# The third mixture of experts of a four-layer fusion kernel, rewritten as one unrolled pipeline on half tiles

## The chip, the cores and the metric

The kernel runs on one core of one Trainium2 chip. The metric is the device time of one execution in microseconds (us). The engines are TensorE (PE, its weight loads PEld), VectorE (DVE), ScalarE (ACT), GpSimd (POOL) and SyncE (SP), each with a queue of its own that runs in order; they wait for each other on semaphores.

## The reference

An image tokenizer (Fourier layers) gives 64 tokens for each of 64 sequences, 32 text tokens are appended, and then `h` of shape 64 x 96 x 64 goes through four layers of attention and feed-forward, each added to its normalised input's residual: `h = h + f(layernorm(h))`. The change touches the feed-forward part of the third layer alone:

```python
def _shared_mlp(x, W1, b1, W2, b2, W3, b3):      # 64 -> 64 -> 128 -> 64
    h = relu(x @ W1 + b1); h = relu(h @ W2 + b2); return h @ W3 + b3
def _experts_mlp(x, eW1, eb1, eW2, eb2, eW3, eb3):   # 4 experts, 64 -> 128 -> 64 -> 64
    h = relu(einsum('baf,efh->ebah', x, eW1) + eb1); h = relu(einsum('ebah,ehg->ebag', h, eW2) + eb2)
    return moveaxis(einsum('ebag,ego->ebao', h, eW3) + eb3, 0, -1)
gates = softmax(x @ gW + gb); topv, topi = top_k(gates, 2); topw = softmax(topv)
return shared + sum(take_along_axis(all_out, topi) * topw)
```

All experts are computed for all tokens; a token's share is zero for the two experts it does not choose. Everything is float32.

## The kernel before, in words

`H` (96 tokens on the partitions, 64 sequences, 64 features) stays in SBUF through all stages. `early_fusion_kernel` builds nine stages one after the other. Each stage is a `Stage` with blocks of its own: at its end all engines meet and its semaphores are cleared. The stage of the change is `build_mlp2` (line 1870), between the Gauss attention and the difference attention. It works on groups of G = 4 sequences (TG = 384 token columns), NG = 16 groups.

One turn of its loop (a hardware loop, `Fori`, on each of TensorE, ScalarE and VectorE) does the five expert units of group n (`units`) and, between them, the norm and the routing of group n + 1 (`front`). A unit, padded so that all five look alike (65 x 128, 128 x 128, 128 x 64), is on TensorE: first layer into H1 (line 1926, its bias as a 65th row of x), second layer into H2 (line 1933), `pick`, a matmul of a 5 x 128 selector with the turned shares, which lays one expert's share over 128 partitions (line 1936), and four outputs of 64 columns summed over the experts in bank Y (line 1942). ScalarE evicts with relu (lines 1984, 1990), VectorE multiplies by the share (line 2030). At the end four matmuls add the output biases, weighted by the shares (line 1948), and VectorE adds Y to H (line 2037).

The front: the norm's moments on VectorE for 4 sequences (`Norm.steps`, lines 122 to 132), a square root on ScalarE (line 160), four transposes (line 151), the logits (line 1247), softmax, the two best and their softmax in some twenty small VectorE operations (`Router`, lines 1206 to 1242) with two exponentials on ScalarE (line 1216), four transposes of the shares (line 1254) and their copy (line 1261). The shares of group n + 1 must be there before its units' `pick`. Where each step stands in the queues is set by the tuples of line 1901:

```python
pe_at, act_at, dve_at = (3, 4), (1, 3, 4, 5), (0, 0, 1, 3, 4, 4, 4)
```

The first and second mixtures (`build_routed_mlp`, line 1264) are written without loops, with row tiles of 64 (line 1394) and column tiles of 64 (line 1406), and a norm of 16 sequences at a time; the change does not touch them.

## Time and profile before

| | us |
|---|---|
| median of 3 runs | 10159.71 (10135.25 to 10166.75) |
| profiled execution | 10141.19 |
| its span | 10139.4 |
| PE busy | 9356.4 (92%) |
| DVE busy | 5123.8 (51%) |
| ACT busy | 4450.6 (44%) |

The span is the time from the first to the last recorded instruction. Busy times are over all nine stages, so a stage must be read from its own stretch. A f32 matmul has two records in the trace, a transpose one; each has a weight load beside it. Records of TensorE overlap, so a group's mean is longer than the distance from one record to the next. The granted clock is a share of 2.4 GHz: 0.50 is the lower of its two levels, 1.2 GHz.

### The profile page before, as it was taken

How to read it: one execution, taken by the hardware profiler on the slowest of the kernel's cores; microseconds unless marked ns; L12 is line 12 of the kernel's file. 1: busy time of each engine (PE TensorE's matmuls, PEld its weight loads, DVE VectorE, ACT ScalarE, POOL GpSimd, SP SyncE). 2: the span in 40 equal slices, each digit the busy share in tenths (PEclk: the TensorE clock that was granted, in tenths of full speed). 3: DMA queues.
4: the chain of work that ended last, by engine and by line, in shares of the span. 5: the costliest groups of instructions: out<-in, count | busy, mean ns of one | idle time of the engine just before them, and what ended most of it. 6: DMA issues, size and time to landing. Idle time of an engine off the chain costs nothing. (4 is left out here: it accounts for less than half of the span.)

```text
span 10139.4 us, 170416 instructions
## 1 busy us (share of the span) xinstructions
PE 9356.4 (92%) x62970; PEld 5509.0 (54%) x62970; DVE 5123.8 (51%) x13083; ACT 4450.6 (44%) x8833; POOL 1283.0 (13%) x1700
## 2 busy tenths in 40 slices
PE   6988999999999898667889876999999999999998
PEld 4554555555444464334655564566666666666665
DVE  1232222222333465444322596777777777777764
ACT  2222222222223475434533463555555555555554
POOL 1111111111000124111000021111111111111110
PEclk7788999998999999578965687999999999999998
DMA  6667897797856204011000002434434444434442
GB/s 169 171 190 202 215 246 210 206 257 192 205 146 166 72 2 97 13 36 28 2 4 0 3 7 80 116 105 112 110 105 111 109 107 112 109 105 111 109 112 66
DMA packets 782942, 1144.90 MB, mean 113 GB/s; under 512 B 132452, under 2 KB 557700, under 8 KB 758314
## 3 DMA queue, kind: packets, MB, share of 16 engines
q1 hardware_dynamic: 731082, 956.13, 38.0%
q0 software_dynamic: 51072, 178.29, 4.8%
q8 instruction: 492, 8.06, 0.3%
q14 instruction: 296, 2.42, 0.1%
HBM read 783.54 MB, written 199.49 MB: 97 GB/s over the span
## 5 line engine op out<-in xcount | busy, mean ns | idle before, releaser
L2618 PE MATMUL pk_kv<-pk_wt,pk_table 128*128 128x384 f32 x8192 | 2978.6, 485 | 0.0
L3011 DVE SCALAR_TENSOR_TENSOR pk_wt<-pk_sc,pk_ex 128x768 f32<-128x768 f32 x2048 | 1954.8, 955 | 1092.4 <-ACT pk_ex L2784 1078.3
L2784 ACT ACTIVATE pk_ex<-pk_sc,pk_shift 128x768 f32<-128x768 f32 x2048 | 1835.1, 900 | 1098.6 <-PE pk_sc L2606 1098.6
L2618 PEld LDWEIGHTS pk_kv<-pk_wt,pk_table 128*128 128x128 f32 x8192 | 1493.1, 189 | 686.1
L657 ACT ACTIVATE ft_vtmp<-ft_pa,ft_conv_b 128x512 f32<-128x512 f32 x512 | 352.2, 688 | 1936.7 <-PE ft_pa L545 1936.7
L538 PE MATMUL ft_pa<-ft_img,ft_conv_w 96*32 96x504 f32 (+1 forms) x9216 | 1121.0, 622 | 1.8 <-DMA ft_img<-ft_acts_scratch 1.8
L2606 PE MATMUL pk_sc<-pk_stack,pk_sel 96*128 96x384 bf16 x4096 | 1008.0, 327 | 2.0 <-DVE pk_wt L3011 1.3
L769 DVE SCALAR_TENSOR_TENSOR ft_anew<-ft_vtmp 128x512 f32<-128x512 f32 x512 | 354.4, 692 | 864.8 <-ACT ft_vtmp L657 836.8
L2606 PEld LDWEIGHTS pk_sc<-pk_stack,pk_sel 96*128 96x128 bf16 x4096 | 376.3, 99 | 577.5 <-issue 313.3
L538 PEld LDWEIGHTS ft_pa<-ft_img,ft_conv_w 96*32 96x32 f32 x9216 | 269.2, 113 | 618.9 <-issue 546.4
L545 PE MATMUL ft_pa<-ft_inv_w,ft_zt 128*128 128x256 f32 x2048 | 600.6, 418 | 0.0
L545 PEld LDWEIGHTS ft_pa<-ft_inv_w,ft_zt 128*128 128x128 f32 x2048 | 368.0, 200 | 271.3 <-issue 178.8
L756 DVE COPY ft_zt<-ft_pb 128x512 f32<-128x512 f32 x256 | 177.0, 691 | 612.3 <-PE ft_pb L520 612.3
L2554 POOL TENSOR_TENSOR pk_p<-pk_p,pk_sums 96x768 f32<-96x768 f32 x64 | 93.8, 1466 | 2747.0 <-DVE pk_sums L3034 2747.0
L1464 ACT ACTIVATE f_hw<-f_hb,f_b 128x384 f32<-128x384 f32 x512 | 273.4, 576 | 231.1 <-PE f_hb L1394 229.0
L490 PEld LDWEIGHTS ft_pz<-ft_fall,ft_wall 64*64 64x64 f32 x3840 | 263.1, 218 | 136.3 <-issue 117.3
L392 POOL DMA_DIRECT2D ft_lines_scratch<-ft_y x200 | 108.3, 542 | 1739.8 <-DVE ft_y L722 1730.7
L490 PE MATMUL ft_pz<-ft_fall,ft_wall 64*64 64x32 f32 x3840 | 290.9, 306 | 0.2 <-ACT ft_fall L641 0.2
L1394 PE MATMUL f_hb<-f_xt,f_w 64*128 64x192 f32 x2048 | 257.7, 369 | 22.2 <-ACT f_hw L1464 22.1
L2361 DVE TENSOR_TENSOR a_far<-a_qk 128x1536 f32<-128x1536 f32 x160 | 275.3, 1748 | 0.2
L632 ACT ACTIVATE ft_xt<-ft_pb 128x512 f32<-128x512 f32 x400 | 235.5, 590 | 78.1 <-PE ft_pb L460 78.1
L460 PE MATMUL ft_pb<-ft_ident,ft_anew 128*128 128x128 f32 x1568 | 250.8, 285 | 0.0
(474 smaller groups left out, 12937.2 us busy)
## 6 DMA issues: line engine op xcount, KB each, us to landing
ft_img<-ft_acts_scratch SPq DMA_DIRECT2D x1152, 256.0 KB
pk_table<-in_pk_table_dram SPq DMA_DIRECT2D x128, 2048.0 KB, 8.5
pk_stack<-pk_piece SPq DMA_DIRECT2D x3072, 48.0 KB, 2.2
ft_acts_scratch<-ft_anew POOLq DMA_DIRECT2D x192, 512.0 KB, 7.2
ft_img<-in_x_dram SPq DMA_DIRECT2D x128, 432.0 KB
ft_lines_scratch<-ft_y POOLq DMA_DIRECT2D x200, 256.0 KB, 6.3
ft_y<-ft_lines_scratch SPq DMA_DIRECT2D x400, 128.0 KB, 6.5
f_share<-f_share_scratch SPq DMA_DIRECT2D x32, 768.0 KB, 7.9
```

Source lines behind the costliest of these rows:

```text
L490: mm = pe.matmul(banks[mh][rows, 32 * j:32 * j + 32], wall[rows, :, 16 * q + j], fall[rows, 32 * u:32 * u + 32, 16 * q + j], start=True, s ...
L538: pe.matmul(out[:, :, to], conv_w[:, l - 1, dx, :], img[:, B % RING, s, :, fr], start=(dx == 1), stop=False, skip_group_check=True)
L545: mm = pe.matmul(pa[B % 2][:, 256 * k:256 * k + 256], zt[:, m % 2, 2 * b + k, :], inv_w[:], start=False, stop=True, skip_group_check=True)
L657: act.activation(vtmp[:, B % 2], pa[B % 2][:], ACT.Identity, bias=conv_b[:, l:l + 1]).then_inc(v_ready, 1)
L769: dve.scalar_tensor_tensor(anew[:, 512 * b:512 * b + 512], v, 0.01, v, ALU.mult, ALU.max).then_inc(a_ready, 1)
L1394: mm = pe.matmul(HB[q % 2][:, h, 0:2 * T], w1[p, expert_block(q), :], xt[p, n % RING].rearrange("p j t -> p (j t)"), start=True, stop=True)
L1464: act.activation(hw[:, q % 4].rearrange("p (h t) -> p h t", h=2), HB[q % 2][:, :, 0:2 * T], ACT.Relu, bias=b1[:, expert_block(q):expert_bl ...
L2361: dve.tensor_tensor(far[:, i % 2, h], *sides(i, h), ALU.max).then_inc(far_ready["D"], 1)
L2606: mm = pe.matmul(SC[g % 2][:, k, 0:TG], sel[:, k, :], stack[:, u, c, :], start=True, stop=True)
L2618: mm = pe.matmul(KV[u][:, 0:TG], table[:, u, 2 * c + k, :], wt[:, g % 3, k, :], start=(c == 0 and k == 0), stop=(c == STEPS - 1 and k == 1))
L2784: act.activation(ex[:, g % 2], SC[g % 2][:, :, 0:TG], ACT.Exp, bias=shift[:]).then_inc(ex_ready, 1)
L3011: dve.scalar_tensor_tensor(wt[:, g % 3], SC[g % 2][:, :, 0:TG], 0.0, ex[:, g % 2], ALU.is_ge, ALU.mult).then_inc(wt_ready, 1)
```

## The change

The stage is written anew, unrolled over n = 0 to 16: turn n holds the first part of group n and the last part of group n - 1.

- The four experts go in two pairs, FIRST and SECOND, and the shared one by itself (SHARED), with no padding. The first layer of a pair is two matmuls on the row halves of the array (x is turned twice over, into rows 0 to 63 and 64 to 127), the second layer two matmuls on its column halves into one bank H2. Biases are added by ScalarE's relu.
- Outputs are token-major, [96 tokens, 4 sequences x 2 experts x 64], a bank P for each pair. VectorE multiplies them by the shares (`weigh`) and sums them (`add`). `pick` and the products before the output are gone. The shared output and the bias term (one matmul with a block-diagonal 20 x 256 b3) go into bank SH.
- The shares are turned with one transpose for all 4 sequences instead of four.
- The norm is made for 16 sequences at once (`normalise`, four times in the stage), in steps between the routing of the groups. The square root comes four times instead of 16.
- There are 11 constants instead of 8; VectorE starts the first norm before they are in.

In the diff parts of other lines are left out, among them most of the removed ones, which are printed above, and the layout of the constants.

```diff
-    UNITS, X = 5, 4
+    X, Q = 4, 4
+    PAD, MARK = -1e30, -3e38
+    W = X + 8
...
-        misc, Y, H1, H2, CB = psum[0], psum[1], psum[2:4], psum[4:6], psum[6:8]
-        norm = Norm(ctx, nc, "f2n")
-        route = Router(ctx, nc, "f2r", X)
...
+        H1, H2, P, SH, misc, turn_bank = psum[0:2], psum[2], psum[3:5], psum[5], psum[6], psum[7]
...
+        st, xc, sq = sb("st", [T, 4, Q * G]), sb("xc", [T, Q * G, E]), sb("sq", [T, Q * G, E])
+        xn, xt = sb("xn", [T, 2, Q * G, 2, E]), sb("xt", [128, 2, TG])
+        r1, r2 = sb("r1", [128, 5, TG]), sb("r2", [128, 3, TG])
+        tmp, acc = sb("tmp", [T, 2, G, 2, E]), sb("acc", [T, G, E])
+        val, mark = sb("val", [T, G, W]), sb("mark", [T, G, W])
+        top8, find = sb("top8", [T, G, 8]), sb("find", [T, G, 8])
...
-        pe_at, act_at, dve_at = (3, 4), (1, 3, 4, 5), (0, 0, 1, 3, 4, 4, 4)
...
+            def turn(m):
+                pe.wait_ge(xn_ready, m // Q + 1)
+                if m >= 1:
+                    pe.wait_ge(logits_read, m)
+                for s in range(G):
+                    mm = pe.transpose(misc[:, T * s:T * s + T],
+                                      xn[:, m // Q % 2, G * (m % Q) + s].rearrange("t i e -> t (i e)"), ident[0:T, 0:T])
+                mm.then_inc(turned, 1)
+            def logits(m):
+                pe.wait_ge(xt_ready, m + 1)
+                for s in range(G):
+                    mm = pe.matmul(misc[0:T, TG + X * s:TG + X * s + X], xt[0:64, m % 2, T * s:T * s + T], gate[:],
+                                   start=True, stop=True)
+                mm.then_inc(logits_done, 1)
+            def hidden(n, p):
+                pe.wait_ge(xt_ready, n + 1)
+                if n + p >= 1:
+                    pe.wait_ge(r1_ready, 5 * n + 3 * p)
+                for i in range(2):
+                    rows = slice(64 * i, 64 * i + 64)
+                    mm = pe.matmul(H1[i][:, 0:TG], w1[rows, 1 + p, :], xt[rows, n % 2, :], start=True, stop=True)
+                mm.then_inc(h1_done, 1)
+            def hidden_shared(n):
+                pe.wait_ge(r1_ready, 5 * n + 1)
+                pe.matmul(H1[0][0:64, 0:TG], w1[0:64, 0, 0:64], xt[0:64, n % 2, :], start=True, stop=True).then_inc(h1_done, 1)
+            def second(n, k):
+                if 3 * n + k >= 1:
+                    pe.wait_ge(r2_ready, 3 * n + k)
+                pe.wait_ge(r1_ready, 5 * n + (2, 3, 5)[k])
+                if k == SHARED:
+                    mm = pe.matmul(H2[:, 0:TG], w2s[:], r1[0:64, 4, :], start=True, stop=True)
+                else:
+                    for i in range(2):
+                        mm = pe.matmul(H2[64 * i:64 * i + 64, 0:TG], w2p[:, k + i, :], r1[:, k + i, :], start=True, stop=True,
+                                       skip_group_check=True)
+                mm.then_inc(h2_done, 1)
+            def out(n, k):
+                pe.wait_ge(r2_ready, 3 * n + k + 1)
+                if n >= 1:
+                    if k == SHARED:
+                        pe.wait_ge(shared_read, n)
+                    else:
+                        pe.wait_ge(prod_ready, 2 * (n - 1) + k // 2 + 1)
+                for s in range(G):
+                    if k == SHARED:
+                        mm = pe.matmul(SH[0:T, E * s:E * s + E], r2[:, k, T * s:T * s + T], w3s[:], start=(s == 0), stop=False,
+                                       skip_group_check=True)
+                    else:
+                        mm = pe.matmul(P[k // 2][0:T, 128 * s:128 * s + 128], r2[:, k, T * s:T * s + T], w3p[:, k // 2, :],
+                                       start=True, stop=True)
+                mm.then_inc(out_done, 1)
+            def turn_shares(n):
+                pe.wait_ge(comb_ready, n + 1)
+                if n >= 1:
+                    pe.wait_ge(combt_ready, n)
+                pe.transpose(turn_bank[0:G * (X + 1), 0:T], comb[:, n % 2].rearrange("t s x -> t (s x)"), ident[0:T, 0:T]
+                             ).then_inc(comb_turned, 1)
+            def bias(n):
+                pe.wait_ge(combt_ready, n + 1)
+                pe.matmul(SH[0:T, 0:G * E], combt[:, n % 2, :], b3[:], start=False, stop=True, skip_group_check=True
+                          ).then_inc(shared_done, 1)
             pe.wait_ge(consts_in, 16 * len(consts))
...
+            turn(0)
+            logits(0)
+            for n in range(NG + 1):
+                now, last = live(n), live(n - 1)
+                if now:
+                    hidden(n, 0)
+                if last:
+                    second(n - 1, SECOND)
+                    out(n - 1, FIRST)
+                if now:
+                    hidden_shared(n)
+                if live(n + 1):
+                    turn(n + 1)
+                if now:
+                    second(n, FIRST)
+                if last:
+                    out(n - 1, SHARED)
+                    turn_shares(n - 1)
+                if now:
+                    hidden(n, 1)
+                if live(n + 1):
+                    logits(n + 1)
+                if last:
+                    out(n - 1, SECOND)
+                if now:
+                    second(n, SHARED)
+                if last:
+                    bias(n - 1)
 
...
+            deviation(0)
...
+            keep_turned(0)
+            for n in range(NG + 1):
+                now, last = live(n), live(n - 1)
+                if now:
+                    relu(n, 0)
+                    exponential(2 * n + 1)
+                if last:
+                    relu_second(n - 1, SECOND)
+                if now:
+                    relu_shared(n)
+                if live(n + 1):
+                    keep_turned(n + 1)
+                if now:
+                    relu_second(n, FIRST)
+                if last:
+                    keep_shares(n - 1)
+                if now:
+                    relu(n, 1)
+                    exponential(2 * n + 2)
+                    relu_second(n, SHARED)
+                if n % Q == 1 and n // Q + 1 < NG // Q:
+                    deviation(n // Q + 1)
 
...
+            def normalise(c):
+                x = H[:, Q * G * c:Q * G * (c + 1), :]
+                chain(dve.tensor_reduce(st[:, 0], x, AX.X, ALU.add))
+                chain(dve.tensor_scalar(st[:, 0], st[:, 0], 1.0 / E, None, ALU.mult))
+                yield
+                chain(dve.tensor_tensor(xc[:], x, over(st[:, 0], E), ALU.subtract))
+                yield
+                chain(dve.tensor_tensor(sq[:], xc[:], xc[:], ALU.mult))
+                yield
+                chain(dve.tensor_reduce(st[:, 1], sq[:], AX.X, ALU.add))
+                dve.tensor_scalar(st[:, 2], st[:, 1], 1.0 / E, EPS, ALU.mult, ALU.add).then_inc(var_ready, 1)
+                yield
+                dve.wait_ge(std_ready, c + 1)
+                chain(dve.reciprocal(st[:, 1], st[:, 3]))
+                if c >= 2:
+                    dve.wait_ge(turned, Q * (c - 1))
+                for i in range(2):
+                    e = dve.tensor_tensor(xn[:, c % 2, :, i, :], xc[:], over(st[:, 1], E), ALU.mult)
+                e.then_inc(xn_ready, 1)
+                dve.wait_ge(xn_ready, c + 1)
+                yield
+            def scores(m):
+                dve.wait_ge(logits_done, m + 1)
+                if m >= 1:
+                    dve.wait_ge(comb_ready, m)
+                src = misc[0:T, TG:TG + G * X].rearrange("t (s x) -> t s x", s=G)
+                dve.tensor_tensor(ex[:], src, gate_b[:].unsqueeze(1).to_broadcast([T, G, X]), ALU.add).then_inc(logits_read, 1)
+                dve.wait_ge(logits_read, m + 1)
+                chain(dve.tensor_reduce(small[:, 0], ex[:], AX.X, ALU.max))
+                dve.tensor_tensor(ex[:], ex[:], over(small[:, 0], X), ALU.subtract).then_inc(exp_in, 1)
...
+            def weigh(n, p):
+                dve.wait_ge(out_done, 3 * n + 2 * p + 1)
+                if p == 0:
+                    dve.wait_ge(comb_ready, n + 1)
+                dve.tensor_tensor(tmp[:, p], P[p][0:T].rearrange("t (s i e) -> t s i e", s=G, i=2),
+                                  comb[:, n % 2, :, 2 * p:2 * p + 2].unsqueeze(3).to_broadcast([T, G, 2, E]), ALU.mult).then_inc(prod_ready, 1)
+            def add(n):
+                h = group_of(H, n)
+                dve.wait_ge(prod_ready, 2 * n + 2)
+                chain(dve.tensor_tensor(tmp[:, 0], tmp[:, 0], tmp[:, 1], ALU.add))
+                chain(dve.tensor_tensor(acc[:], tmp[:, 0, :, 0], tmp[:, 0, :, 1], ALU.add))
+                dve.wait_ge(shared_done, n + 1)
+                dve.tensor_tensor(acc[:], acc[:], SH[0:T, 0:G * E].rearrange("t (s e) -> t s e", s=G), ALU.add
+                                  ).then_inc(shared_read, 1)
+                dve.wait_ge(shared_read, n + 1)
+                chain(dve.tensor_tensor(h, h, acc[:], ALU.add))
...
+            scores(0)
+            norm = iter(())
+            for n in range(NG + 1):
+                now, last = live(n), live(n - 1)
+                if n % Q == 0 and n // Q + 1 < NG // Q:
+                    norm = normalise(n // Q + 1)
+                if last:
+                    weigh(n - 1, 0)
+                if now:
+                    softmax(n)
+                    best()
+                if last:
+                    weigh(n - 1, 1)
+                if now:
+                    choose()
+                for _ in range((2, 2, 1, 0)[n % Q]):
+                    next(norm, None)
+                if now:
+                    shares(n)
+                if live(n + 1):
+                    scores(n + 1)
+                if last:
+                    add(n - 1)
```

## Rows read from the trace of the kernel before

**Rows 1.** The page's 40 slices: the granted TensorE clock in tenths.
```profile
PEclk7788999998999999578965687999999999999998
```

**Rows 2.** Windows (this, first, second mixture): us; PE, PEld, DVE, ACT, POOL busy; clock; DMA.
```profile
5174.00:5696.00 522.00, 521.48 (x1492) 295.37 (x1491) 134.66 (x621) 152.37 (x281) 0.00 (x0) 0.50 0.00 0
3836.00:4091.00 255.00, 237.86 (x1686) 122.74 (x1686) 156.14 (x501) 150.53 (x299) 126.29 (x110) 1.00 0.46 97
4426.00:4723.00 297.00, 251.03 (x1621) 129.49 (x1621) 154.49 (x577) 134.69 (x270) 42.19 (x42) 0.91 0.17 38
```

**Rows 3.** Timeline of one turn of the loop: start us, us, engine, line, operation.
```profile
5500.97 0.90 PE L1254 MATMUL f_ps<-f_ident,f2r_comb 96*128 96x96 f32 x4
...
5502.36 0.34 PEld L1926 LDWEIGHTS f_ps<-f_xt,f_w 65*128 65x128 f32 x1 [0.30 <-issue]
5503.00 0.34 PEld L1926 LDWEIGHTS f_ps<-f_xt,f_w 65*128 65x128 f32 x1 [0.30 <-issue]
...
5507.27 0.50 PEld L1926 LDWEIGHTS f_ps<-f_xt,f_w 65*128 65x128 f32 x2 [1.08 <-issue]
...
5511.70 1.35 PEld L1942 LDWEIGHTS f_ps<-f_w,f_hw 128*96 128x96 f32 x8 [1.08 <-issue]
...
5512.94 0.55 PEld L1926 LDWEIGHTS f_ps<-f_xt,f_w 65*128 65x128 f32 x2
...
5530.07 0.16 DVE L1210 TENSOR_REDUCE f2r_small<-f2r_ex 96x4 f32<-96x16 f32 x1
...
5531.31 0.08 DVE L1228 MATCH_VALUE_LOAD f2r_mark<-f2r_find,f2r_val 96x8 f32 x1
...
5533.70 0.61 PEld L1254 LDWEIGHTS f_ps<-f_ident,f2r_comb 96*128 96x128 f32 x4 [0.16 <-DVE f2r_comb L1242]
```

**Rows 4.** Groups of this stage: count, busy us, mean ns, idle before.
```profile
L1936 PE MATMUL f_ps<-f2r_combt,f_pick 5*128 5x384 f32 x160 | 131.5, 923 | 0.0
...
L1990 ACT ACTIVATE f_r<-f_ps,f_b 128x384 f32<-128x384 f32 x80 | 46.3, 579 | 55.5 <-PE f_ps L1933 55.5
...
L160 ACT ACT_TABLE_LOAD x16 | 20.5, 1283 | 11.8 <-DVE f2n_st L128 11.5
```

**Rows 5.** Timeline: first operation of the stage, first loop load, last operation.
```profile
5156.89 0.48 DVE L106 MEMSET f2n_xn<- 96x512 f32 x1 [2.44 <-PEq L39]
...
5174.26 0.55 PEld L1926 LDWEIGHTS f_ps<-f_xt,f_w 65*128 65x128 f32 x2
...
5695.52 0.42 DVE L2037 TENSOR_TENSOR H<-H,f_ps 96x256 f32<-96x256 f32 x1 [3.61 <-PE f_ps L1948]
```

**Rows 6.** Timeline of the second mixture, at both clocks.
```profile
4392.99 1.55 PE L1406 MATMUL f_ps<-f_hw,f_w 128*64 128x384 f32 x4
...
4394.47 1.65 PE L1394 MATMUL f_hb<-f_xt,f_w 64*128 64x192 f32 x8
...
4397.47 1.21 DVE L1543 TENSOR_REDUCE f_st<-H 96x16 f32<-96x1024 f32 x1
...
4397.72 0.87 PE L1406 MATMUL f_ps<-f_hw,f_w 128*64 128x384 f32 x4
...
4398.52 0.92 PE L1394 MATMUL f_hb<-f_xt,f_w 64*128 64x192 f32 x8
...
4399.37 0.87 PE L1406 MATMUL f_ps<-f_hw,f_w 128*64 128x384 f32 x4
...
4412.07 0.89 PE L1417 MATMUL f_ps<-f_twice,f_acc 128*96 128x64 f32 x8
...
4412.90 0.92 PE L1394 MATMUL f_hb<-f_xt,f_w 64*128 64x192 f32 x8
```

**Rows 7.** The page's costliest groups: a copy of 512 columns from PSUM.
```profile
L756 DVE COPY ft_zt<-ft_pb 128x512 f32<-128x512 f32 x256 | 177.0, 691 | 612.3 <-PE ft_pb L520 612.3
```

**Rows 8.** Windows of 2 us in the second mixture.
```profile
4618.00:4620.00 2.00, 0.17 (x1) 0.09 (x1) 1.60 (x6) 0.24 (x1) 0.30 (x1) 1.00 0.00 0
4622.00:4624.00 2.00, 2.00 (x8) 0.59 (x10) 0.57 (x2) 0.59 (x3) 0.00 (x0) 0.50 0.02 5
```

235 lines of the change are left out of this document (95 added, 140 removed).

## The prediction

> **What bounds the kernel now.** I read the page first. The row of the granted clock has a trough from slice 20 to 22, the only long one in the second half [rows 1]; the chain that ended last lies in the product keys at the end and says nothing of this stage. The stages are separated by barriers (every engine passes the end of a block), so what the third mixture saves is taken from the total whole, and what it does inside counts by its own limit. So I went to the windows of this stage and, for comparison, of the two earlier mixtures, which are already unrolled and run pairs of half-height and half-width tiles [rows 2]. The reader is to see two things: TensorE's records cover 521.5 of 522 us here, VectorE 135, ScalarE 152; and the granted clock is 0.50 for the whole stage (the lower level, 1.2 GHz), whereas it is 1.00 and 0.91 in the other two, with a smaller busy share of TensorE.
>
> Then the timeline of one turn of the loop [rows 3]. From one transpose of shares to the next it takes 5533.70 - 5500.97 = 32.73 us. One expert unit (w1, w2, pick, four outputs) is 5512.94 - 5507.27 = 5.67 us, of which the outputs are 1.24 and the three matmuls of 384 columns 4.43, or 1.48 each. Five units are 28.4 us; gate, bias and eight transposes are the rest. TensorE's queue is the bound, at the lower clock, and little waits between. The `pick` matmul alone, which spreads a share over 128 rows, is 10 of some 94 records a turn and has nearly a third of TensorE's time [rows 3, 4].
>
> The loop runs 16 times: 16 x 32.73 = 524 us, and with 17 us of start the stage fills 5156.9 to 5695.9, 539 us [rows 5].
>
> **The change, part by part.** TensorE per group of 4 sequences, before and after:
> - Matmuls of 384 columns: 15 before. After, 4 pairs (two row tiles for w1, two column tiles for w2) and 2 single ones of the shared expert. Does a pair cost one matmul or two? The second mixture has such pairs, at both clocks [rows 6]. At the lower clock the column pair (4 records of 384 columns) goes 4392.99 to 4394.47 = 1.48 us, the same as one matmul of 384 columns here [rows 3]. At the full clock it goes 4397.72 to 4398.52 = 0.80, and the row tiles (8 records of 192) 4398.52 to 4399.37 = 0.85. A pair is one. Lower: 6 x 1.46 = 8.8 us. Full: 4 x 0.82 + 2 x 0.75 = 4.8 us.
> - Outputs: 20 matmuls of 64 columns before; now 8 of 128 and 4 of 64. Four of 64 take 1.24 us at the lower clock [rows 3] and 0.83 at the full (4412.07 to 4412.90) [rows 6]. A record of 384 columns follows the one before after 5503.00 - 5502.36 = 0.64 us [rows 3], and a matmul is two records, so 64 more columns are 2 x 0.64 / 6 = 0.21, at the full clock 0.11. Sum 2 x 2.2 + 1.35 = 5.8, full 2 x 1.26 + 0.83 = 3.35.
> - Bias: 4 matmuls become one of 256 columns: two thirds of 384, about 1.0, full 0.55. Transposes of shares: 4 become 1, about 0.2. Transposes of x (0.6) and logits (1.3, full 0.9, as the outputs' eight records) stay.
> - Sum: 17.7 us at the lower clock, 10.4 at the full, against 32.7.
>
> ScalarE: before, 10 evictions of 384 columns, three copies, and two table loads of 1.28 us a group (16 of sqrt [rows 4] and as many of exp). Now 8 evictions at about 0.47 to 0.58, a copy, a small copy, two exps: 5.2 us a group. The square root comes once in four groups, so some 8 loads stay of 32. All of it lay beside TensorE; it buys time only because TensorE is now short.
>
> VectorE: the five products of 384 go; two weighings of 512 elements from PSUM come (0.69 each by the copy of 128x512 [rows 7]), and in `add` one of 512 and three of 256 (about 2.05). Routing: softmax and best two 5530.07 to 5531.31 = 1.24; from there the match to the last share and the transpose is 2.39 with a wait for exp, of which I give 1.26 to `choose` and 0.8 to `shares` [rows 3]; scores, now with the gate's bias, three small operations of 0.2. The norm of 16 sequences at once takes 1.21 us for each of six passes over 1024 elements [rows 6], 8.1 us with the small ones, or 2.0 a group. Sum 9.3 us. VectorE is thus nearly as long as TensorE at the full clock.
>
> **The new turn.** The three queues are in fixed order, so I follow them from `second(n-1, SECOND)` at 0, full clock. TensorE: that pair 0.8, out FIRST to 2.1, shared hidden to 2.85, turn to 3.45. `second(n, FIRST)` needs bank H2, so relu_second(SECOND), which in ScalarE's queue is behind the exponential, which needs `scores`. VectorE finished `choose` at -0.95; two norm steps (2.65), shares (0.8) and scores (0.6) bring exp_in at 3.1, exp to 3.35, relu to 3.95. So TensorE waits 0.5 us and starts at 4.0: pair 4.8, out SHARED 5.65, turn_shares 5.85, hidden pair 6.7, logits 7.6, out SECOND 8.85. `weigh(n-1, 1)` waits for this (9.05), then `choose`, whose exp stands in ScalarE's queue before relu_second(n, SHARED): 9.05 + 0.65 + 1.26 + 0.3 + 0.6 = 11.9, where the next second(SECOND) starts. Turns without norm steps save 0.55. In three turns sqrt and the two table loads come before the first relus: 1.2 more. Mean 11.9 us over 15 turns. The wait for `weigh` has `choose`, `shares`, `scores` and `add` behind it; this is the stall that becomes the next limit, not an engine.
>
> What these prices may lack: a change of tile shape. Column pair and row tiles together take 0.80 + 0.85 [rows 6]; two matmuls of 384 columns with no gap would be 1.28 at the full clock, half of the four records of 0.64 [rows 3]. So a change costs at most 0.19 us, and at least nothing. A turn has some twelve changes, five of them on the part from 4.0 to 8.85, two already in the pair price: 0.5 us more. The Trainium skill, "TensorEngine Tiling (Array Packing)", Tiling Modes, says that changing the tiling mode drains TensorE, which speaks against a turn that mixes five shapes. If all twelve were paid at 0.19 on the path, the sum would be 1.7 us a turn or 26 us worse; the trace shows the drain only as these 0.19 at most.
>
> Period 12.4 us. Start: VectorE no longer waits for constants, 8.1 us of norm from 5157 give xn at 5165.3, xt at 5166.6, logits, and the first hidden at 5168; before, it was 5174.26, after the routing [rows 5]. The first turn is at the lower clock and starved, 10 us: 5178. Then 15 x 12.4 = 186, and 6.5 us from the last second(SECOND) to the last add: 5371. Before 5695.9: 325 us less. Bounds: 15 x 10.4, TensorE alone, gives 355 us less; 15 x 18 at the lower clock gives 239 less. I take the value near the full clock because both stages with such pairs have it.
>
> What is free: 11 constants instead of 8 (three more issues of about 0.4 us on SP) land behind the first norm. H is read by the norm only a group of 16 ahead, and nothing outside the stage moves. Unrolled code: the first mixture issues 1686 matmul records in 255 us at clock 1.00 [rows 2], 6.6 a us; here it is 59 in 12.4 us, 4.8.
>
> The profiled execution took 10141.2 us (span 10139.4), 18.5 us under the median of the three, inside their spread of 31. 10141 - 325 = 9816 is the sum against it; for a median I add half of the difference: 9825.
>
> **The clock.** That this stage stays at 0.50 with TensorE recorded as busy all through is the strangest row [rows 2]. In the second mixture the clock rises with the first pairs: the column pair at 4392.99 takes 1.48 us and the one at 4397.72 takes 0.80 [rows 6]. It falls once a turn there, behind a stretch of 2 us in which matmuls cover 0.17 us [rows 8], and comes back, so that the mean is 0.91 [rows 2]. My turns have waits of 0.5 to 1 us, in three turns near 2. So I expect the full clock after the first turn and an occasional short fall. The Trainium skill, "TensorE: Matmul & The Clock Gate", Part 1, says that the default is throttled and that activity releases the throttle. By that alone this stage should be at the full clock already, and the change would bring less: the row contradicts it. That the new order releases it rests on the likeness to the two other mixtures alone.
>
> **Rivals.**
> 1. The stage stays at the lower clock, as now. For: single matmuls of the shared expert, small outputs and transposes stay. Against: pairs. Then TensorE is the bound with 17.7, say 18 us a turn, and hides both waits: 5178 + 270 + 9 = 5457, 239 less, 9902, as median 9911. Chance 0.14.
> 2. The clock goes up and down, because the waits at second(FIRST) and second(SECOND) come out as long as the one in front of the fall [rows 8]. Mean of both, 15.2 us a turn: 5413, 283 less, 9867 as median. For: second mixture at 0.91 [rows 2]. Against: even there the mean loss is small. Chance 0.12. The Trainium skill, "TensorE: Matmul & The Clock Gate", section "A second HAM failure mode: psum-queue depth-cycling", tells of the same: short idle times between groups of matmuls, while PSUM banks are cycled, make the clock oscillate.
> 3. Slower: the chain over the single bank H2. Every one of the three second layers shares it, each with a ScalarE eviction that stands behind an exponential that waits for VectorE. If no stretch overlapped, a turn would be TensorE 18 + ScalarE 5.2 + VectorE 9.3 plus ten hand-overs of 0.2 = 34.5 us: 5178 + 15 x 34.5 + 20 = 5716, 20 us more than now, 10161 against the profile. It decides from 32.7 us a turn on. Against: above, only 3 us of VectorE and ScalarE stand between two TensorE pieces. 0.02.
> 4. The pairs don't run side by side here (384 columns on row tiles is no row of before): four times 0.48 more, 1.4 on the path, 21 us: 9846. In the likeliest case's range.
>
> **How the numbers follow.** Forecast 0.70, rival 1 0.14, rival 2 0.12, rival 3 0.02, something unseen near no change 0.02. Own range of the likeliest 9785 (TensorE alone is the bound) to 9860; the range of 8 in 10 takes in rivals 1 and 2: 9785 to 9920. Within 0.3% (30 us, about what can be told from no change) of 10160 lies nothing but the unseen case and a part of rival 3: same 0.02, slower 0.02, faster 0.96.
>
> **What would show it.** Stage of 214 us from the first memset or norm to the last H; clock 0.9 or more in it; TensorE busy near 85%, its largest waits before second(SECOND) for relu_second (behind VectorE's choose) and before second(FIRST); pairs of 384 columns at 0.8; some 8 table loads. Wrong, if the clock row is 0.5, if the period is over 14 at full clock, or if the next stages change.

## The result, and the profile after

The changed kernel takes 9829.57 us, median of 4 runs (9819.42 to 9838.29); the kernel before, on the same chip, 10147.48 us, median of 4 (10129.76 to 10166.75). The ratio is 0.9676, 95% interval 0.9658 to 0.9694: 318 us less. Forecast were 9825 us. The time came out as forecast; the reason given for the clock did not, and two errors of opposite sign cancelled, which was luck. Most of this part is about that.

The page of the profile after, its head, its first group of rows and the row of the granted clock, which answers to [rows 1]. The trough over slices 20 to 22 was three slices wide and is now one (slice 21, counted from 0, at 7):

```profile
span 9817.6 us, 168484 instructions
...
PE 9032.9 (92%) x62410; PEld 5326.6 (54%) x62410; DVE 5117.5 (52%) x13004; ACT 4389.2 (45%) x8749; POOL 1285.6 (13%) x1700
...
PEclk7788999999999999859997879999999999999998
```

The windows of the changed stage, from its first constant's transfer to the next stage's first one, and of the two earlier mixtures, which answer to [rows 2] (us from and to; length; busy us and records of PE, PEld, DVE, ACT, POOL; granted clock; DMA):

```profile
5154.30:5378.90 224.60, 201.68 (x944) 112.83 (x944) 132.45 (x583) 93.97 (x204) 0.00 (x0) 0.74 0.01 4
3836.00:4091.00 255.00, 238.57 (x1690) 123.45 (x1690) 157.30 (x501) 150.15 (x298) 127.16 (x111) 1.00 0.46 96
4426.00:4723.00 297.00, 252.47 (x1639) 131.03 (x1639) 156.60 (x580) 136.26 (x273) 43.52 (x43) 0.92 0.17 39
```

The same window of the kernel before, cut in the same way:

```profile
5156.70:5697.90 541.20, 524.07 (x1504) 297.61 (x1504) 141.78 (x662) 156.47 (x288) 0.00 (x0) 0.50 0.00 1
```

541.2 - 224.6 = 316.6 us of the 321.8 that lie between the two profiled executions (10141.19 and 9819.42) are in this stage. The stage begins 2.4 us earlier, and what follows it is 2.8 us shorter; the other mixtures are as they were. So the whole gain is in the stage, as the barriers between stages let one expect.

Inside the stage, one window for each turn, from one addition to H to the next (same columns). The first turns and the last are left out; the last three rows are turns of groups after which no norm is due:

```profile
5198.02:5215.86 17.84, 17.84 (x61) 9.66 (x60) 8.88 (x38) 5.61 (x13) 0.00 (x0) 0.50 0.00 0
5215.86:5226.84 10.98, 10.70 (x63) 5.76 (x61) 6.36 (x34) 5.14 (x12) 0.00 (x0) 0.97 0.01 2
5226.84:5239.10 12.26, 11.12 (x68) 6.04 (x67) 8.87 (x37) 5.97 (x14) 0.00 (x0) 1.00 0.00 0
5239.10:5249.94 10.84, 9.05 (x57) 5.28 (x55) 8.78 (x37) 6.69 (x14) 0.00 (x0) 1.00 0.01 2
5249.94:5265.22 15.28, 14.96 (x54) 8.38 (x55) 8.88 (x37) 5.39 (x13) 0.00 (x0) 0.55 0.00 0
...
5298.58:5314.12 15.54, 15.23 (x53) 8.73 (x53) 8.88 (x38) 5.38 (x13) 0.00 (x0) 0.50 0.00 0
5314.12:5329.61 15.49, 15.49 (x53) 7.95 (x51) 6.35 (x34) 4.45 (x10) 0.00 (x0) 0.50 0.00 1
5329.61:5342.87 13.26, 12.99 (x71) 7.44 (x69) 6.36 (x35) 6.04 (x15) 0.00 (x0) 0.89 0.01 1
5342.87:5352.78 9.91, 9.63 (x60) 5.48 (x59) 6.35 (x34) 5.14 (x12) 0.00 (x0) 1.00 0.01 2
5352.78:5362.70 9.92, 9.64 (x60) 5.48 (x59) 6.36 (x34) 5.14 (x12) 0.00 (x0) 1.00 0.00 0
```

The reader is to see two populations. At the full clock a turn is 9.92 to 12.26 us, at the lower one 15.3 to 17.8. The clock is at the lower level for the first 62 us of the stage, and falls twice more, from 5250 to 5262 and from 5298 to about 5331. In the first row and in the one from 5314.12 TensorE is busy without a gap and the clock is still at 0.50.

The timeline of one turn without norm steps at the full clock (start us, us, engine, line, operation, idle before and what ended it):

```profile
5350.26 0.87 PE L1957 MATMUL f_ps<-f_r,f_w2p 128*64 128x384 f32 x4 [0.28 <-ACT f_r L2047]
5351.06 1.11 PE L1973 MATMUL f_ps<-f_w3p,f_r 128*96 128x128 f32 x8
5352.10 0.86 PE L1947 MATMUL f_ps<-f_xt,f_w 64*64 64x384 f32 x2
...
5355.07 0.92 PE L1942 MATMUL f_ps<-f_xt,f_w 64*128 64x384 f32 x4
...
5355.82 0.76 PE L1932 MATMUL f_ps<-f_gate,f_xt 64*96 64x4 f32 x8
...
5356.51 1.11 PE L1973 MATMUL f_ps<-f_w3p,f_r 128*96 128x128 f32 x8
...
5357.73 0.69 DVE L2155 TENSOR_TENSOR f_tmp<-f_ps,f_comb 96x512 f32<-96x512 f32 x1 [2.69 <-PE f_ps L1973]
...
5359.24 0.17 DVE L2140 TENSOR_TENSOR f_ex<-f_val,f_small 96x16 f32<-96x16 f32 x1
5359.45 0.21 ACT L2027 ACTIVATE f_ex<-f_ex 96x16 f32<-96x16 f32 x1 [2.37 <-DVE f_ex L2140]
5359.57 0.56 ACT L2047 ACTIVATE f_r<-f_ps,f_b 128x384 f32<-128x384 f32 x1
...
5360.18 0.20 PEld L1957 LDWEIGHTS f_ps<-f_r,f_w2p 128*64 128x64 f32 x4 [0.89 <-ACT f_r L2047]
```

The last five rows are the chain that the prediction followed: the outputs of SECOND (5356.51), `weigh` (5357.73), `choose` up to the difference for the exponential (5359.24), the exponential, the relu that is queued behind it, and the next second(SECOND) at 5360.18, 9.92 us after the last. It is there in every turn at the full clock.

### The profile page after: what moved, and what is told of

Same layout as the page of the kernel before. It is cut to its first block and busy times, and to the rows that moved or that the text cites. A ratio compares the mean times of both kernels' runs of the same rounds, so it can differ in the third digit from the quotient of the medians.

```text
span 9817.6 us, 168484 instructions
## 1 busy us (share of the span) xinstructions
PE 9032.9 (92%) x62410; PEld 5326.6 (54%) x62410; DVE 5117.5 (52%) x13004; ACT 4389.2 (45%) x8749; POOL 1285.6 (13%) x1700
```

## The experiments

All were run beside the kernel before (medians 10147.3, 10155.53 and 10152.52 us in three groups of runs). A kernel's stage does not begin at the same time in each execution: between 5152 and 5203 us in these profiles, though nothing ahead of it differs. Totals of single executions thus say little below 0.5%, and I compare the length of the stage, from its first constant's transfer to the next stage's. Each of these lengths is from one profiled execution.

| kernel | total us (runs) | stage from | stage us | mean clock |
|---|---|---|---|---|
| before | 10147.48 (4) | 5156.7 | 541.2 | 0.50 |
| changed | 9829.57 (4) | 5154.3 | 224.6 | 0.74 |
| e5, changed again | 9829.15 (1) | 5177.5 | 204.3 | 0.84 |
| e1, before, pick on 128 rows | 9943.42 (1) | 5152.3 | 347.3 | 0.83 |
| e2, before, no pick | 9950.87 (1) | 5161.4 | 343.5 | 0.69 |
| e8, e1 without square root | 9988.06 (1) | 5203.1 | 344.2 | 0.84 |
| e3, changed, no pairs | 9822.08 (1) | 5168.2 | 212.9 | 0.94 |
| e12, e3 with half-height first layers | 9842.54 (1) | 5186.7 | 218.6 | 0.93 |
| e4, changed, exponentials later | 9825.16 (4) | 5200.4 | 189.6 | 0.91 |
| e6, changed, all rows in use | 9801.82 (1) | 5165.7 | 196.0 | 0.89 |
| e7, e4 and e6 together | 9790.19 (4) | 5167.4 | 184.9 | 0.92 |
| e10, changed, matmuls in the first wait | 9811.46 (1) | 5176.1 | 198.2 | 0.90 |
| e9, e7 with norm steps later | 9832.77 (1) | 5181.3 | 210.5 | 0.81 |
| e11, e9 and e10 together | 9832.9 (4) | 5179.0 | 212.6 | 0.81 |

**What kept the clock of the old stage down?** The prediction left this open and put the rise down to pairs. The old loop has one large piece of work on 5 of the 128 rows: `pick`, 131.5 of TensorE's 521.5 us, a quarter [rows 2, 4] (the bias matmuls, also on 5 rows, stay in all these runs of the old order). e1 keeps the old order and the number of matmuls and lets `pick` have 128 rows, of which those beyond the fifth are zeros:

```diff
-        w3, b3, pick = sb("w3", [128, UNITS, E]), sb("b3", [UNITS, E]), sb("pick", [UNITS, UNITS, 128])
+        w3, b3, pick = sb("w3", [128, UNITS, E]), sb("b3", [UNITS, E]), sb("pick", [128, UNITS, 128])
...
-                        pe.matmul(CB[k % 2][:, 0:TG], pick[:, k, :], route.combt[0:UNITS, :],
+                        pe.matmul(CB[k % 2][:, 0:TG], pick[:, k, :], route.combt[:, :],
```

> The kernel before, with the pick matmul on 128 rows in place of 5 (the added rows of both operands are zero), so the same columns and the same order. Theory A (the gain of the change is less work on TensorE, the clock is a smaller part): nothing moves, stage 539 us at clock 0.50. Theory B (the gain is the clock, and this stage is at the lower level because a third of its streaming is on 5 rows): the clock rises to 1.00 after the first turns, the turn falls from 32.7 to 17 or 18 us, stage about 300 us, 240 less.

It takes 204 us off the total and 194 off the stage with not one instruction fewer (1504 records of TensorE, as before). Theory A (nothing moves) is out; theory B named 240 us and a turn of 17 to 18. Two turns of e1 in windows, each with all 94 records of a turn, for which the loop before took 32.73 us [rows 3]:

```profile
5295.11:5316.03 20.92, 18.94 (x94) 12.74 (x94) 8.75 (x42) 9.66 (x18) 0.00 (x0) 0.83 0.00 0
5316.03:5336.76 20.73, 18.72 (x94) 12.66 (x94) 8.75 (x42) 9.66 (x18) 0.00 (x0) 0.86 0.00 0
```

The granted clock dips once a turn, and stretches of 2 us show where:

```profile
5292.00:5294.00 2.00, 1.39 (x15) 1.18 (x14) 1.78 (x19) 0.00 (x0) 0.00 (x0) 1.00 0.00 0
5294.00:5296.00 2.00, 0.82 (x5) 0.83 (x6) 1.14 (x6) 0.63 (x2) 0.00 (x0) 0.59 0.00 0
5296.00:5298.00 2.00, 2.00 (x5) 0.95 (x5) 0.00 (x0) 0.98 (x2) 0.00 (x0) 0.50 0.00 0
5298.00:5300.00 2.00, 2.00 (x5) 1.18 (x4) 0.00 (x0) 0.49 (x1) 0.00 (x0) 0.50 0.00 0
5300.00:5302.00 2.00, 2.00 (x5) 1.08 (x5) 0.64 (x2) 1.86 (x2) 0.00 (x0) 0.70 0.00 0
5302.00:5304.00 2.00, 2.00 (x13) 1.44 (x12) 1.83 (x6) 0.00 (x0) 0.00 (x0) 1.00 0.00 0
```

The row of the timeline in that gap names what TensorE waits for, the shares of the next group:

```profile
5295.18 0.90 PE L1254 MATMUL f_ps<-f_ident,f2r_comb 96*128 96x96 f32 x4 [1.78 <-DVE f2r_comb L1242]
```

At the lower clock VectorE's routing was hidden behind TensorE (0.16 us of waiting at this place, [rows 3]); with TensorE fast it is a wait of 1.8 us, and behind it the clock is at 0.50 for nearly 6 us of this turn. In e2 `pick` is left out together with VectorE's wait for it (TensorE's wait for the turned shares stays), so the output lacks the shares:

```diff
-                        pe.matmul(CB[k % 2][:, 0:TG], pick[:, k, :], route.combt[0:UNITS, :],
-                                  start=True, stop=True).then_inc(c_done, 1)
...
-                    dve.wait_ge(c_done, UNITS * n + e + 1)
...
-                    dve.tensor_tensor(hw[:, e % 2], r2[:, e % 2], CB[e % 2][:, 0:TG], ALU.mult).then_inc(hw_ready, 1)
+                    dve.tensor_tensor(hw[:, e % 2], r2[:, e % 2], H2[e % 2][:, 0:TG], ALU.mult).then_inc(hw_ready, 1)
```

> The kernel before without the pick matmul; the product on VectorE reads bank H2 in place of the laid-out shares, so the shares are left out of the experts' outputs. Theory A: five times 1.5 us less a turn, 32.7 to about 25.2, at clock 0.50: stage about 420 us, 120 less. Theory B: the clock rises as well, turn 13 to 14 us, stage about 240.

343.5 us, within 4 of e1, with 160 records of TensorE fewer: its mean clock is 0.69 where e1 has 0.83, behind the same wait of 1.78 us for the shares. Neither theory had that: A named 420 us at 0.50, B about 240. So leaving `pick` out brings no more than giving it all rows: its work, 3 us a turn by its records at the full clock, is eaten by the clock again, and the difference between 5 rows and 128 was worth 194 us. e8 is e1 without the square root (a copy in its place, so the output is not normalised) and so without the table loads of each turn:

```diff
-                norm.deviation(act, m)
+                act.wait_ge(norm.var_ready, m + 1)
+                act.activation(norm.st[:, 3], norm.st[:, 2], ACT.Copy).then_inc(norm.std_ready, 1)
```

> The kernel before with pick on 128 rows, and the square root of the norm left out (a copy in its place), so that ScalarE switches no tables: 32 loads of 1.28 us go. With pick on 128 rows the turn is 20.5 us at a mean clock of 0.84, of which TensorE's records cover 18.9. Theory H (table loads stand in the chain that binds this turn): 2 to 2.5 us a turn less, stage 347 to 310. Rival I (the chain goes through the norm and the routing on VectorE in their fixed places; the loads lie beside it): stage 340 to 347.

344.2 against 347.3, turns of 19.73 to 20.93 as in e1 (19.73 to 20.92): ScalarE is 41 us less busy in the stage, and nothing follows. The table loads of the old order were covered, as the prediction had it. With 344.2 us at a mean clock of 0.84 it also repeats e1's stage in a second execution.

**Are the pairs what holds the clock up?** e3 takes the pairs out of the changed kernel: the first layers read all 128 rows of the twice-turned x, with zeros in the other half of the weights, and the second layers are two accumulated matmuls of 128 columns, also with zeros.

```diff
-                    mm = pe.matmul(H1[i][:, 0:TG], w1[rows, 1 + p, :], xt[rows, n % 2, :], start=True, stop=True)
+                    mm = pe.matmul(H1[i][:, 0:TG], w1[:, 1 + 2 * p + i, :], xt[:, n % 2, :], start=True, stop=True)
-                        mm = pe.matmul(H2[64 * i:64 * i + 64, 0:TG], w2p[:, k + i, :], r1[:, k + i, :], start=True, stop=True,
-                                       skip_group_check=True)
+                        mm = pe.matmul(H2[:, 0:TG], w2p[:, k + i, :], r1[:, k + i, :], start=(i == 0), stop=(i == 1))
```

> The changed kernel with the four pairs taken apart: each matmul of the two expert layers works on the whole array with zeros in the other half (the second layers accumulate in the same bank), all else as it is. Theory A: each pair costs one more matmul of 384 columns, 0.5 us at the full and 1.2 at the lower clock; with the same mix of clocks (mean 0.76) about 3 us a turn, stage 223 to about 270. Theory B (the pairs are what raises the clock): 0.50 from end to end, turns of 15.5 to 17.8 plus 5, so 21 to 23 us, stage 350 to 370.

Turns of e3:

```profile
5230.97:5244.85 13.88, 13.59 (x69) 8.27 (x69) 8.87 (x37) 6.09 (x14) 0.00 (x0) 1.00 0.00 0
5244.85:5256.80 11.95, 11.07 (x58) 6.82 (x56) 8.79 (x38) 6.71 (x14) 0.00 (x0) 1.00 0.01 2
...
5339.88:5351.41 11.53, 11.53 (x61) 7.26 (x61) 6.35 (x34) 5.26 (x12) 0.00 (x0) 1.00 0.01 1
```

The clock is better without the pairs than with them, 0.94 in the stage and 1.00 in every turn from 5208 to 5363. A turn without norm steps costs 11.53 us against 9.92, so each of the four pairs saves 0.4 us of the turn at equal clock (0.6 us of TensorE's time, part of which comes back as the wait before second(SECOND)). As the changed kernel runs at 0.74 to 0.84, unpaired (212.9) and paired (204.3 and 224.6) cannot be told apart. The full clock does not need the pairs, and with that the reason falls that the prediction gave for taking the value at the full clock.

e12 asks the other way round whether half-height first layers hold it down:

```diff
-                    mm = pe.matmul(H1[i][:, 0:TG], w1[:, 1 + 2 * p + i, :], xt[:, n % 2, :], start=True, stop=True)
+                    mm = pe.matmul(H1[i][:, 0:TG], w1[0:64, 1 + 2 * p + i, :], xt[0:64, n % 2, :], start=True, stop=True)
```

> The kernel of e3_unpaired with the expert first layers on 64 rows one after the other (both experts of a pair on rows 0 to 63), the second layers on 128 rows as there; the same columns in the same order. Theory B (rows in use raise the clock): half of the streaming of the first layers' rows is gone, so the clock rises later than the 18 us of e3_unpaired or falls between, stage above 225 us. Rival J (what held the stage before at the lower level was the matmul on 5 rows alone; 64 rows are enough): clock 0.9 and stage within 5 us of 213.

They do not: 218.6 us, mean clock 0.93, no fall in any turn (11.7 us without norm steps against e3's 11.5). The first rise came 30 us after the start of the stage, in e3 after 18. Five rows in a quarter of TensorE's time held the clock of the old loop down from end to end; 64 rows in a larger share (5.2 of a turn's 11.7 us in e12) did not do that here. Whether they delay the rise is open (below).

**How much of it is the execution?** e5 is the changed kernel, run and profiled again.

> The changed kernel as it is, profiled once more, to see which part of its stage repeats. Theory E (the clock in the stage is set by the instructions): stage 224.6 us again within 5, the clock rising after some 60 us and falling in the same turns. Rival F (the phases of the clock differ between executions): turns of the same kind have the same length at the same clock (9.92 at the full), but the stage differs by 10 us or more, anywhere from 185 to 240.

The stage is 204.3 us, 20 less than in the first profile, of the same program. The clock rises 44 us after the start instead of 62 and falls once instead of twice. Of turns that both have at the full clock none differs by more than 0.1 us (12.26, 10.84, 9.92). The whole execution is 10 us longer all the same (9829.15 against 9819.42 of the one profiled first): the stage began 23 us later, and what follows it took 7 us more. What is read from one profile about the clock of this stage is good to some 20 us and no better. This holds for every stage length of the new order in the table; turns compared at equal clock are sharper.

**Can the wait before second(SECOND) go?** In the chain above the relu stands behind an exponential that waits for `choose`. e4 moves the exponentials behind the relus:

```diff
                     relu(n, 0)
-                    exponential(2 * n + 1)
                 if last:
                     relu_second(n - 1, SECOND)
                 if now:
+                    exponential(2 * n + 1)
                     relu_shared(n)
...
-                    exponential(2 * n + 2)
                     relu_second(n, SHARED)
+                    exponential(2 * n + 2)
```

> The changed kernel with both exponentials of a turn one relu later in ScalarE's queue, so that no second layer waits for VectorE's choice. Theory C (the wait named in the prediction binds the turn at the full clock): the wait of 0.9 us before second(SECOND) goes, 9.92 to 9.2 us in a turn without norm steps, some 10 turns at the full clock: 6 to 8 us less, and up to 20 if the clock falls less often. Rival D (VectorE's own queue binds the turn; the exponential only comes later for it): same within 2 us, or slower by the 0.5 us a turn by which the exponentials come later, 5 us.

9825.16 us, median of 4 (9800.39 to 9856.15), ratio 0.9675 (0.9642 to 0.9708): no difference in the total that can be told. In the turns it is plain: without norm steps 9.58 us instead of 9.92, with TensorE busy for all of it.

```profile
5356.33:5365.91 9.58, 9.58 (x62) 5.49 (x61) 6.36 (x35) 5.26 (x13) 0.00 (x0) 1.00 0.01 2
```

So theory C's wait is gone, but its 9.2 us was too low, because TensorE's own work takes 9.58. The stage of 189.6 us is 15 and 35 shorter than the two of the changed kernel; 15 turns of 0.34 us are 5 of these, and the rest is the clock (mean 0.91), which one profile does not settle.

e6 lets gate, shared expert and its second layer use all 128 rows, with zeros in the added ones (the eviction of the shared first layer writes all 128 as well); number and width of the matmuls stay, except that the shared first layer now has 128 columns of weights instead of 64:

```diff
-                    mm = pe.matmul(..., xt[0:64, m % 2, T * s:T * s + T], gate[:], ...)
+                    mm = pe.matmul(..., xt[:, m % 2, T * s:T * s + T], gate[:], ...)
-                pe.matmul(H1[0][0:64, 0:TG], w1[0:64, 0, 0:64], xt[0:64, n % 2, :], start=True, stop=True)
+                pe.matmul(H1[0][:, 0:TG], w1[:, 0, :], xt[:, n % 2, :], start=True, stop=True)
-                    mm = pe.matmul(H2[:, 0:TG], w2s[:], r1[0:64, 4, :], start=True, stop=True)
+                    mm = pe.matmul(H2[:, 0:TG], w2s[:], r1[:, 4, :], start=True, stop=True)
```

> The changed kernel with the three kinds of matmul that use 64 rows alone (logits, both layers of the shared expert) on 128 rows, the added rows zero; no more columns and no other order. Theory B (rows in use raise the clock, as 128 rows in the pick matmul did): clock 0.90 or more in the stage, stage 190 to 200 us against 224.6. Rival G (these are too few of the columns, some 1500 of 4500 streamed in a turn; what keeps the clock is the waits): clock as in the changed kernel, 0.7 to 0.9, and no difference beyond what the kernel shows against itself.

196.0 us, turns of 9.72 instead of 9.92. The clock first rises 18 us after the start, but falls at 5202 and at 5250. The 0.2 us a turn is real (three turns of 9.67 to 9.72); what the stage gains beyond that is not clear of what e5 shows as chance.

e7 has both edits.

> Both edits: full rows, and the exponentials one relu later, which took turns at the full clock from 9.92 to 9.58. Theory B with C: the clock is 0.95 or more from the second turn on, stage 180 us, total 40 us under the changed kernel. Rival G: stage 190 us as with the later exponentials alone, the total within what the rest of the kernel varies (20 us).

9790.19 us, median of 4 (9782.07 to 9798.11), ratio to the kernel before 0.9639 (0.9616 to 0.9662). Its slowest run is 21 us faster than the fastest of the changed kernel, in another group of runs whose kernel before was 8 us slower: this is the best version here. The gain against the changed kernel is 39 us, theory B with C named 40, but with a clock of 0.95 or more; it was 0.92. The stage and its turns:

```profile
5167.40:5352.30 184.90, 157.20 (x944) 90.64 (x944) 132.45 (x583) 94.33 (x205) 0.00 (x0) 0.92 0.02 4
```

```profile
5276.77:5287.69 10.92, 9.49 (x59) 5.47 (x59) 8.78 (x37) 6.38 (x12) 0.00 (x0) 1.00 0.01 2
5287.69:5298.70 11.01, 9.41 (x59) 5.34 (x59) 8.87 (x37) 6.55 (x17) 0.00 (x0) 1.00 0.00 0
5298.70:5309.98 11.28, 11.17 (x52) 6.97 (x53) 6.36 (x34) 3.78 (x10) 0.00 (x0) 0.70 0.01 2
...
5319.78:5328.96 9.18, 9.18 (x61) 5.43 (x59) 6.36 (x35) 5.28 (x13) 0.00 (x0) 1.00 0.01 2
```

With 9.18 us a turn and TensorE busy for 9.18, the turns without norm steps are at TensorE's own limit. In e4 that limit was 9.58, with the same number of matmuls of the same width. The 0.4 us stand where pieces on 64 rows met pieces on 128. From its start to the next piece's, the shared first layer takes 0.65 us instead of 0.79, the shared second 0.74 instead of 0.84, and the outputs of SECOND, which are the same instructions in both, 0.94 behind logits on 128 rows (5322.78 to 5323.72 in e7) and 1.04 behind logits on 64 (5359.71 to 5360.75 in e4). The pair of first layers, now followed by another height, takes 0.84 instead of 0.75. So a change of height costs some 0.1 us here, an estimate from these four differences. What is left are VectorE's norm steps (turns of 11) and one fall of the clock.

**Three attempts to go on, none of which paid.** e10 puts six matmuls of 512 columns, whose result is not used, into TensorE's first wait for the norm, so that the clock is up at the start:

```diff
+            for _ in range(6):
+                pe.matmul(psum[0][:, :], H[:, 0:2, :].rearrange("t s e -> t (s e)"), H[:, 0:8, :].rearrange("t s e -> t (s e)"),
+                          start=True, stop=True)
             pe.wait_ge(consts_in, 16 * len(consts))
```

> The changed kernel with six matmuls of 512 columns on H in TensorE's queue before the first transposes, their result overwritten unread. In the changed kernel the clock reached 1.00 only 62 us after the start of the stage, and 44 us in the second profile. Theory K (the start at the lower level is what the late rise comes from; once up, it stays until a long wait): full clock from the first turn, 20 to 30 us less in the stage, about 180 to 195. Rival F (phases differ between executions whatever the start): it falls again in the starved first turn and the stage is anywhere from 190 to 225.

The six run for the first 7 us, and the clock is at 1.00 from 4 to 10 us after the start. Then it is at 0.50, back at 1.00 from 18 us after the start, and at 0.50 again from about 35 to 48. The stage, 198.2 us, is 6 shorter than the shorter one of the changed kernel, which two such profiles cannot tell from chance; rival F's fall in the starved first turn is there.

e9 is e7 with VectorE's norm steps moved behind `shares` and `scores`, so that these come sooner, and the square root one turn later:

```diff
-                for _ in range((2, 2, 1, 0)[n % Q]):
-                    next(norm, None)
                 if now:
                     shares(n)
                 if live(n + 1):
                     scores(n + 1)
+                for _ in range((2, 2, 1, 0)[n % Q]):
+                    next(norm, None)
```

> The kernel of e7_rows_late with the norm steps of a turn behind the scores in VectorE's queue, and the square root in the third turn of four. Turns with norm steps take 11.0 to 11.5 us there, those without 8.7 to 9.2. Theory L (the norm steps cost by standing before the shares and scores that the next exponential waits for): turns with norm steps fall to 10 us, stage 185 to 176. Rival M (VectorE is the limit of these turns: 8.9 of 11 us busy, plus its hand-overs): at most 0.3 us a turn, stage 182 to 186.

25.6 us worse in the stage than e7. Both theories named 186 or less. e11, e9 with the early matmuls of e10, is the same with 212.6 and shows why in its waits:

> Full rows, later exponentials, later norm steps and the six matmuls ahead together. If K and L hold: stage 168 us, total about 9772. If F and M hold: as e7_rows_late, stage 182 to 187, total 9782 to 9798.

The waits of TensorE in e11, then in e7 (engine, tile and line, what it waited for; us in all, times, longest):

```profile
PE f_ps L1970 <- DVE f_acc L2167: 7.4, 5, 2.4
PE f_ps L1925 <- DVE f_xn L2108: 6.8, 3, 2.3
```

```profile
PE f_ps L1925 <- DVE f_ex L2115: 5.1, 5, 1.0
PE f_ps L1970 <- DVE f_acc L2164: 4.9, 9, 1.3
PE f_ps L1947 <- ACT f_r L2035: 2.4, 2, 1.2
```

The last norm step (two passes of 1.2 us that write xn) came to stand where `turn` of the next group already waits for xn, and ahead of `add`, for which the shared outputs' bank waits. The total of waiting is not much larger (14.2 against 12.4 us), but it is in pieces of over 2 us instead of about 1. After 5212 TensorE has six waits of over 2 us in e11 (the last end at 5307.5 and 5333.5), and the clock falls six times, within 3 us of the end of each; in e7 it falls once between 5203 and 5349. A turn with such a wait, and the turn behind it:

```profile
5212.62:5226.19 13.57, 11.34 (x59) 6.39 (x59) 8.96 (x38) 7.44 (x14) 0.00 (x0) 0.85 0.00 1
5226.19:5237.87 11.68, 11.57 (x42) 6.50 (x41) 6.36 (x35) 3.65 (x8) 0.00 (x0) 0.50 0.00 1
```

e11 takes 9832.9 us, median of 4 (9818.02 to 9847.63), ratio 0.9687 (0.9667 to 0.9706): no better than the changed kernel, and all four of its runs are slower than all four of e7. I had seen VectorE's steps as filler that can stand anywhere; they can't where a buffer of theirs is the next thing that TensorE reads.

## Why the prediction was right in the number and wrong in a reason

- **The bound.** Right: TensorE's queue, and a stage at the lower clock. The stage alone carries the gain, and nothing else moved by more than 3 us. (The lower bound of 9785 leaves out the 9 us that the forecast adds for the median; with them it is 9795. That changes nothing here.)
- **TensorE's pieces.** A column pair of 384 goes 5350.26 to 5351.06 = 0.80, forecast 0.80 to 0.82; the row pair 5355.07 to 5355.82 = 0.75, a shape that had no row before. Rival 4, that row pairs of 384 do not run side by side, is out: in e3 the same two matmuls one after the other take 1.4 (4 records at 5343.04, the next piece at 5344.45). Outputs of a pair 1.04 against 1.26 forecast. For changes of shape the prediction added 0.5 us a turn on top of its pieces, and that was not needed: with five shapes on the path the pieces sum to less than it forecast without them. The changes are not free, though: e7 against e4 shows some 0.1 us for each, inside the pieces. The Trainium skill, "TensorEngine Tiling (Array Packing)", Tiling Modes, has a change of mode drain TensorE; the 0.4 us a turn between e4 and e7 agree with that, and a loss of 26 us, which the prediction worked out for 0.19 us a change, did not come.
- **The new turn.** Forecast 12.4 us at the full clock over 15 turns. Measured at the full clock: 12.26, 10.84, 11.96 and 8.7 in a round of four with norm steps (those of e5), 9.92 without. With 11 turns of the first kind and 4 of the second that is 11 x 10.9 + 4 x 9.92 = 160 us, or 10.6 a turn. The term was 1.8 us too large: some 0.5 for changes of shape, the rest shorter output pieces and less of `choose` on the path. From `weigh` to the next second(SECOND) it took 5360.18 - 5357.73 = 2.45 against 11.9 - 9.05 = 2.85.
- **The waits.** Right in kind and place: second(SECOND) behind relu and exponential (0.28 at TensorE, 0.89 at its weight load, in nearly every turn at the full clock), second(FIRST) and the shared first layer in turns with table loads. The eight table loads are there (four of sqrt, four of exp, 1.28 us each). TensorE is busy for 90% of the stage where 85% was forecast. VectorE's work per group is 8.3 us (132.45 in 16 groups) against 9.3, ScalarE's 5.9 (93.97) against 5.2.
- **The clock.** This step failed. "The full clock after the first turn and an occasional short fall", 0.9 or more: measured 0.74, and 0.84 in e5; it came after 62 and 44 us, and the falls are a turn or three long. From the first second(SECOND), at 5177.16, to the sixteenth, at 5369.03, it is 191.9 us, 32 more than the 160 at the full clock. Against the forecast of 15 x 12.4 = 186, the turns were put 26 us too high and the clock's loss 32 too low: 6 us together, and the last addition to H starts at 5376.57 where 5371 was forecast. That the two terms met is luck: in e5 the same program's stage is 20 us shorter, from the clock alone.
- **Why the clock rises at all.** "Both stages with such pairs have it" was a likeness, not a cause. e3 has no pairs and the best clock, e1 has neither pairs nor the new order and has 0.83. What the change most likely did to the clock is that it did away with `pick`, which ran for a quarter of the time on 5 rows (the prediction and e1's expectation say a third; 131.5 of 521.5 us is a quarter, and 5 x 1.57 of 32.73 us as well). 194 of the 317 us can be had by giving `pick` all rows and changing nothing else; the rest, 347.3 to 224.6 or 204.3, is the new turn. In e1 a turn of 20.92 has the wait of 1.78 and nearly 6 us at the lower clock, which cost 2.9; the 16 us that remain are TensorE's work at the full clock, against 9.6 in the changed turn. Of these 6.4 us, 3.2 are `pick` itself (5 x 0.64). So a shorter turn does count (no `pick`, pairs, wider outputs, one bias matmul), for some two fifths of the gain.
- **Rival 1**, the stage stays at the lower clock, might have been right had the change kept `pick`; no run has the new turn with it. (Its price used outputs of 2.2 us a pair, where 1.24 + 4 x 0.21 is 2.1.) It was given 0.14 on a reading of the pairs, when the row to look at was in hand: 5 x 384, with 131.5 us of busy time [rows 4]. **Rival 2**, a clock that goes up and down with a mean of both (15.2 us a turn, 9867), is in kind what happened; 12.8 us a turn were measured, since the turns at either clock are shorter than it took. The Trainium skill, "TensorE: Matmul & The Clock Gate", section "A second HAM failure mode: psum-queue depth-cycling", describes a clock that oscillates from short idle times between groups of matmuls. The trace agrees in kind: each fall in the steady part of the changed kernel stands in or after a turn with table loads, where TensorE is idle for 0.68 and 1.12 us within 3 us; in e11, with waits over 2 us, it falls six times after 5212. The Trainium skill, "TensorE: Matmul & The Clock Gate", Part 1, also has activity release the throttle. These traces do not agree with that as it stands: the loop before, with TensorE recorded as busy all through, stayed at 0.50 for 541 us. **Rival 3** was far off: no steady turn passed 17.84 us.

These are the two waits and the stretches of 2 us around the first fall in the changed kernel (columns as above); the table loads stand at 5245.17 and 5248.23:

```profile
5247.80 0.86 PE L1947 MATMUL f_ps<-f_xt,f_w 64*64 64x384 f32 x2 [0.68 <-ACT f_r L2035]
5250.26 1.29 PE L1957 MATMUL f_ps<-f_r,f_w2p 128*64 128x384 f32 x4 [1.12 <-ACT f_r L2047]
```

```profile
5244.00:5246.00 2.00, 1.72 (x9) 0.50 (x8) 1.93 (x6) 1.51 (x3) 0.00 (x0) 1.00 0.01 4
5246.00:5248.00 2.00, 1.32 (x11) 1.09 (x10) 1.76 (x7) 1.39 (x4) 0.00 (x0) 1.00 0.00 0
5248.00:5250.00 2.00, 1.14 (x6) 0.36 (x4) 1.83 (x6) 1.97 (x4) 0.00 (x0) 1.00 0.00 0
5250.00:5252.00 2.00, 1.74 (x7) 0.72 (x8) 1.85 (x10) 1.46 (x4) 0.00 (x0) 0.64 0.00 0
```

**What stays open.** Why the first rise comes 17 or 18 us after the start of the stage in e3, e6, e7 and e9 and 44 and 62 in the changed kernel. It looks as if all rows in use help (e12, with half rows, takes 30), but e4 has half rows and rises within 20 us, and e5 shows what chance does; nothing was run that holds the rest of the execution fixed. Few rows are also not all that keeps a busy TensorE at the lower level: the changed kernel, which has no matmul on 5 rows, was at 0.50 with TensorE busy without a gap from 5177 to 5216 and from 5299 to 5331, and then rose. What ended these stretches is not known. Nor is it shown why the same turn with table loads, with the same waits of 0.68 and 1.12 us, lets the clock fall at 5250 and 5298 and in e5 at 5267, and not in e5 at 5315.

## What to carry to other kernels

Where TensorE is busy all through and the clock is at 0.50, look for the matmul that uses few of the 128 rows and takes much of the time, and try giving it all rows with zeros: that one edit was worth 194 us of 10150 here, before any new order. Then look for the waits of TensorE that the slow clock had covered (1.8 us a turn for the routing), because they come out at the full clock and take part of it back; here many short ones cost less than nearly the same sum in pieces of 2 us (12.4 us of waits in e7, 14.2 in e11, 43 us between their totals). And two terms that are each wrong can give a total that is right to 5 us: check them one by one in the trace, not by the sum.
